# Six silus on ScalarE, and the second tile of tokens normalised by GpSimd and projected inside the step loop

## The chip, the cores and the metric

The kernel runs on all eight cores of one Trainium2 chip. Each core takes four of the 32 batches, and no core talks to another. The time of a run is the device time of the slowest core, in microseconds (us). The profile is one execution on the slowest core, core 7.

## The reference

For `x` of 32 batches x 256 tokens x 128 channels the reference returns `x + attention(xn) + ffn(xn)`, where `xn` is the layer norm of `x` (no gain or offset).

```
xn   = (x - mean) / sqrt(var + 1e-5)
q, k = rope(xn Wq' + bq), rope(xn Wk' + bk)      # 16 heads of 8
v    = xn Wv' + bv
attn = softmax(q k' / sqrt(8)) v  Wo' + bo
s    = sigmoid(xn Wr');  top-4 of 32 experts, taken from the best 2 of 4 groups; weights scaled to 2.5
ffn  = sum over chosen experts  w_e * down_e(silu(gate_e xn) * up_e xn)  + a shared expert of the same form
```

Every expert is computed for every token and weighted by zero where it was not chosen.

## The kernel before, in words

A core has 1024 tokens, in two tiles of 512. An expert is 64 wide, so two of them make one 128x128 product: 16 pairs and the shared expert are 17 "kinds", and with two tiles there are 34 numbers `m` (tile 0 is `m` 0 to 16). Matrix products that need more than one rounded pass are split: `product` makes three matmuls of two rounded parts (`xs[0]`, `xs[1]` of the tokens; two parts of each weight). The first part is rounded by ScalarE, the rest is subtracted by GpSimd (weights) or VectorE (tokens).

Ahead of the loop comes a prologue. TensorE multiplies zeros to stay busy (`warm`). `statistics` and `scales` on VectorE make mean and reciprocal root of both tiles at once; `normalise` is shared by ScalarE and VectorE (`OWN`); `turn_x(i)` transposes tile `i`, `keep_x(i)` (ScalarE) and `rest_x(i)` (VectorE) split it. `project(0, n)` makes q and k of tile 0, `rope` turns them (VectorE), `round_qk` and `rest_qk` split them. `values_in` makes v and the router logits of all eight blocks of 128 tokens, and `values_out` reads them with a tanh (for the sigmoid) and a copy.

Then follows a loop over steps `s` from -4. `half(s)` gives the number `q` of a half step of the experts, or nothing in a step listed in `PAUSES`: an even `q` is `gate(q/2)`, an odd one `up(q/2)`. Around these each engine does what the step lists name, in the order in which it is written in the loop:

- TensorE: `select_late`, gate or up, `select_first` (q at `FIRST_SELECTS`), `project_late` (q and k of tile 1, at `PROJECT_STEPS`), `warm` at `FILL_STEPS`, `maxima(s/2)` at even steps (scores for the row maxima), `scores` from step 9 at odd steps, the turns of `turns_at`, `down`, `values`, `turn_max`.
- ScalarE: `keep_late_selected`, the gate's function, `keep_selected`, `keep_late`, `round_qk`, `exponentials`, reads of `misc_bank`, `keep_max`, `split_expert`.
- VectorE: seven parts of `route(0, ...)` in steps -4 to 2, `gated` or `times_up`, `maxima`, the late routing.
- GpSimd: `rope_late`, `rest_qk(1, ...)`, `weighted`, `split_expert`, parts of the late routing.
- SyncE's DMA queue: `spread_heads` (q rows to their places), `spread` (weights of experts), `load_experts(2)` behind `spread(2)` and `spread(3)`, which wait for the last `rest_qk`.

The silu of a gate is made in two instructions: `tanh(m)` on ScalarE from PSUM, then `gated(m)` on VectorE, (tanh + 1) x gate. `times_up(m)` multiplies by half of the up product. `gate(m)` waits for `a_done` of `gated(m-1)`, since it writes the same bank. ScalarE's table is loaded for Sqrt, and once more for Tanh ahead of the loop.

Of the kernel before, what the change touches and what calls it, by code (L numbers as in the profile page):

```python
# [13 lines left out]
P = 128  # L14
# [39 lines left out]

LAG = 9
# [3 lines left out]
PAUSES = (-1, 1, 2, 54, 55, 65)  # L59
# [18 lines left out]
CHAIN = 10  # L78
WEIGHT_LAG = 5
# [3 lines left out]
W_STEPS = (2, 31)  # L83
SELECT_STEPS = (11, 13, 16, 18)
SPREAD_STEP = 3
# [3 lines left out]
WD_STEPS = (23, 25, 27, 30)  # L89
# [31 lines left out]
def program(nc, x, moe_w, attn_w, wo_w, biases, router_b, table, select, out):  # L121
# [58 lines left out]
    LOGITS_IN = [-(-NA * (i + 1) // 3) for i in range(NT)]  # L180
# [22 lines left out]
    with ExitStack() as stack:  # L203
# [13 lines left out]
        XB, VB = (GB, UB), (YB, MB, UB)  # L217
# [19 lines left out]
        unused = sb("unused", [P, 1])  # L237
        shift = sb("shift", [P, NTB])
# [5 lines left out]
        xn = chain[:, 0:2, :].rearrange("p t (a c) -> p (t a) c", a=NA)  # L244
# [71 lines left out]
        xn_done = [sem(f"xn_done{n}") for n in range(NT)]  # L316
# [69 lines left out]
        OWN = (((0,), (1, 2, 3)), ((4, 5), (6, 7)))  # L386
# [4 lines left out]
        def _(sp):  # L391
# [49 lines left out]
            sp.dma_start(batches(x_all[:, 0:NA, :]), blocks_of(x_rows, 0, T)).then_inc(x_in[0], 16)  # L441
# [41 lines left out]
        def _(pe):  # L483
# [16 lines left out]
            def turn_x(i):  # L500
                wait(pe, xn_done[0], i + 1)
                wait(pe, xn_done[1], i + 1)
                for a in range(NA):
                    last = pe.transpose(XB[i][:, a * P:(a + 1) * P], xn[:, i * NA + a, :], ident)
                last.then_inc(xt_done, 1)

            def values_in(i):

                pe.wait_ge(x2_done, i + 1)
                for a in range(i * NA, (i + 1) * NA):  # L510
                    x1, x2 = x_cols(a * P, a * P + P)
                    w1, w2 = wa_cols(WV, D + E)
                    c = (a % 3) * (D + E)
                    last = product(VB[a // 3][:, c:c + D + E], x1, x2, w1, w2)
                    if a % 3 == 2 or a == NTB - 1:
                        last.then_inc(logit_done, 1)
# [13 lines left out]
            def project_late(col):  # L530

                x1, x2 = x_cols(T, 2 * T)
                w1, w2 = wa_cols(col * D, D)
                wait(pe, late_done, col)
# [4 lines left out]
            def misc_free(use):  # L539

                wait(pe, misc_used, misc[use])
                before = sum(step_of["out", c] < step_of[use] for c in range(AU // 2))
# [100 lines left out]
            def values(u):  # L643
                b, g = divmod(u, GROUPS)
                if u == 0:
                    pe.wait_ge(v_ready, 3)
                    pe.wait_ge(v_ones, 1)
                if u % 2 == 0:
# [47 lines left out]
            def gate(m):  # L696
                wait(pe, a_done, m)
                first(m, 0, GB, g_done)

            def up(m):  # L700
                if m == 0:
                    pe.wait_ge(v_ready, 3)
# [28 lines left out]
            for n in range(NT):  # L731
                pe.wait_ge(x_in[n], 16)
# [7 lines left out]
            turn_x(1)  # L740
# [6 lines left out]
            for s in STEPS:  # L747
# [30 lines left out]
        def _(act):  # L778
# [13 lines left out]
            def normalise(i):  # L792
                act.wait_ge(shift_done, 1)
                for a in OWN[i][0]:
                    last = act.activation(xn[:, a, :], x_all[:, a, :], ACT.Identity, scale=rstd[:, a:a + 1], bias=shift[:, a:a + 1])
# [42 lines left out]
            def values_out(n):  # L838

                a, k = 3 * n, min(3, NTB - 3 * n)  # L840
                act.wait_ge(logit_done, n + 1)
                src = VB[n][:, 0:k * (D + E)].rearrange("p (a c) -> p a c", a=k)
# [25 lines left out]
            def tanh(m):  # L868
# [5 lines left out]
                if m < 2:  # L874
# [494 lines left out]
```

## Time and profile before

| | us |
|---|---|
| median of 3 runs | 176.47 (175.91 to 178.35) |
| profiled execution | 175.83 |
| its span on core 7 | 174.3 |
| spans of the eight cores | 171.3 to 174.3 |
| busy of the span: TensorE / VectorE / ScalarE / GpSimd | 162.8 / 109.3 / 99.8 / 97.3 |

The profiled execution takes 1.5 us more than the span of its slowest core, for what lies ahead of the first and behind the last instruction. Times below are counted from the start of the span. In a row of a timeline or chain the first number is the start, the second the length; a bracket at the end names the idle time ahead of it and what ended it.

### The profile page before, as it was taken

To read this page: it belongs to the slowest core of one execution; us is meant where nothing else is said; L and a number is where in the kernel's file an instruction comes from. 1 tells how busy PE (TensorE), PEld (TensorE's weight loads), DVE (VectorE), ACT (ScalarE), POOL (GpSimd) and SP (SyncE) were. 2 spreads that over 40 slices of the span, in tenths; PEclk is the share of its full clock that TensorE was granted. 3 is DMA by queue.
4 is the path that set the end of the run, shared out by engine and by line. 5 is a ranking of instruction groups with operands and counts; after the bars stand their busy time and mean duration, and the time that the engine had idled before them with its cause. 6 is when DMAs were issued, how large, how long until landed. Compare 5 with 4: busy or idle time off the path is not lost.

```text
span 174.3 us, 3768 instructions; the slowest of 8 cores (171.3 to 174.3 us)
## 1 busy us (share of the span) xinstructions
PE 162.8 (93%) x982; PEld 111.7 (64%) x982; DVE 109.3 (63%) x245; ACT 99.8 (57%) x166; POOL 97.3 (56%) x93
## 2 busy tenths in 40 slices
PE   5959997999999989999989999999999999999993
PEld 5856875667464556557745786686677678667331
DVE  1275899798475577757655786677568667626012
ACT  0349893585764656466744666667565666466221
POOL 8508720788487054449790556735475274769700
PEclk9999999999999999999999999999999999999999
DMA  3966912175017991512204246130334122310001
GB/s 83 202 173 124 333 60 60 28 175 115 2 32 174 261 203 45 134 38 59 63 17 109 64 121 153 45 95 0 89 81 121 61 72 57 97 30 0 0 0 60
DMA packets 9988, 15.84 MB, mean 91 GB/s; under 512 B 1584, under 2 KB 4528, under 8 KB 9840
## 3 DMA queue, kind: packets, MB, share of 16 engines
q1 hardware_dynamic: 8720, 14.59, 33.5%
q10 hardware_dynamic: 1248, 1.02, 2.4%
q8 instruction: 9, 0.15, 0.4%
q14 instruction: 11, 0.09, 0.2%
HBM read 13.31 MB, written 0.66 MB: 80 GB/s over the span
## 4 chain that ended last, share of the span: by engine, by line
PE 74%; DMA 9%; DVE 5%; ACT 3%; issue 3%; SPq 1%; POOL 1%; ACTq 0%; DVEq 0%; POOLq 0%
PE y_bank L727 8%; PE misc_bank L654 8%; PE max_banks L622 8%; PE score_banks L639 8%; DMA stage<-moe_w 5%; PE up_bank L490 5%; PE up_bank L492 4%; PE up_bank L491 4%; PE gate_bank L490 4%; DMA x_all<-x 4%; PE gate_bank L492 4%; PE gate_bank L491 4%; PE misc_bank L666 2%; PE y_bank L718 2%; PE y_bank L717 2%
## 5 line engine op out<-in xcount | busy, mean ns | idle before, releaser
L1297 DVE SCALAR_TENSOR_TENSOR chain<-chain,up_bank 128x512 f32<-128x512 f32 x34 | 23.4, 687 | 33.1 <-PE up_bank L492 32.3
L1045 POOL TENSOR_TENSOR chain<-chain,WB 128x512 f32<-128x512 f32 x32 | 40.8, 1283 | 0.0
L1258 DVE TENSOR_REDUCE MX<-max_banks 128x4 f32<-128x1024 f32 x32 | 39.0, 1218 | 0.4 <-PE max_banks L622 0.4
L1059 POOL TENSOR_TENSOR QS<-chain,QS 128x512 fp32r<-128x512 f32 x14 | 18.0, 1288 | 30.3 <-ACT QS L897 30.3
L859 ACT ACTIVATE PT<-score_banks 128x1024 f32<-128x1024 f32 x30 | 30.6, 1020 | 3.8 <-PE score_banks L639 3.8
L878 ACT ACTIVATE chain<-gate_bank 128x512 f32<-128x512 f32 x34 | 20.2, 595 | 15.2 <-PE gate_bank L492 14.9
L1291 DVE SCALAR_TENSOR_TENSOR chain<-chain,gate_bank 128x512 f32<-128x512 f32 x34 | 23.3, 686 | 7.1 <-ACT chain L878 6.0
L622 PEld LDWEIGHTS max_banks<-KS,QM 96*128 96x128 f32 x128 | 18.6, 189 | 4.9 <-issue 3.1
L622 PE MATMUL max_banks<-KS,QM 96*128 96x256 f32 x128 | 21.1, 287 | 0.0
L639 PE MATMUL score_banks<-QM,KS 97*128 97x512 f32 x60 | 19.1, 400 | 1.6 <-ACT KS L830 0.9
L727 PE MATMUL y_bank<-chain,wd 128*128 128x512 f32 x40 | 20.5, 597 | 0.0
L654 PE MATMUL misc_bank<-PT,V 128*9 128x256 f32 x256 | 16.8, 380 | 0.6 <-ACT wT L836 0.6
L490 PE MATMUL up_bank<-xs,wm 128*128 128x512 f32 x34 | 16.9, 496 | 0.0
L986 POOL TENSOR_TENSOR wm<-stage,wm 128x256 fp32r<-128x256 f32 x12 | 8.8, 733 | 12.6 <-ACT wm L786 12.6
L490 PE MATMUL gate_bank<-xs,wm 128*128 128x512 f32 x34 | 14.3, 422 | 0.0
L639 PEld LDWEIGHTS score_banks<-QM,KS 97*128 97x128 f32 x60 | 11.0, 189 | 5.1 <-issue 2.8
L654 PEld LDWEIGHTS misc_bank<-PT,V 128*9 128x9 f32 x256 | 5.5, 90 | 13.4 <-issue 10.0
L897 ACT ACTIVATE QS<-chain 128x512 fp32r<-128x512 f32 x14 | 8.8, 630 | 8.1 <-POOL chain L1045 4.4
L492 PE MATMUL up_bank<-xs,wm 128*128 128x512 f32 x34 | 13.4, 395 | 0.0
L492 PE MATMUL gate_bank<-xs,wm 128*128 128x512 f32 x34 | 13.4, 394 | 0.0
L491 PE MATMUL gate_bank<-xs,wm 128*128 128x512 f32 x34 | 13.4, 394 | 0.0
L491 PE MATMUL up_bank<-xs,wm 128*128 128x512 f32 x34 | 13.4, 394 | 0.0
(199 smaller groups left out, 267.8 us busy)
## 6 DMA issues: line engine op xcount, KB each, us to landing
WB<-wide SPq DMA_DIRECT2D x32, 256.0 KB, 4.3
stage<-moe_w SPq DMA_DIRECT2D x2, 768.0 KB, 8.9
QM<-QS SPq DMA_DIRECT2D x32, 48.0 KB
wd<-moe_w SPq DMA_DIRECT2D x1, 1088.0 KB, 11.2
WB<-moe_w SPq DMA_DIRECT2D x1, 640.0 KB, 10.6
y<-x_all SPq DMA_DIRECT2D x4, 128.0 KB, 1.7
PT<-attn_w SPq DMA_DIRECT2D x1, 336.0 KB, 7.4
x_all<-x SPq DMA_DIRECT2D x1, 256.0 KB, 6.5
```

The costliest lines, as they stand in the source:

```text
L490: pe.matmul(out, w1, x1, start=start, stop=False)
L491: pe.matmul(out, w2, x1, start=False, stop=False)
L492: return pe.matmul(out, w1, x2, start=False, stop=stop)
L622: last = pe.matmul(MXP[:, e * T + q * L:e * T + (q + 1) * L], QM[0:STACK, u % QM_SLOTS, 2 * hp + e, q * P:(q + 1) * P], KS[0:STACK, i, g, ...
L639: last = pe.matmul(score_bank(a)[:, kb * T:(kb + 1) * T], KS[0:ROWS, i, g, j * L + kb * P:j * L + (kb + 1) * P], QM[0:ROWS, u % QM_SLOTS, ...
L654: last = pe.matmul(MB[TILE * j:TILE * j + VW, (g % 2) * L:(g % 2 + 1) * L], V[:, b * QB + kb, GH * g + j, :], PT[:, (2 * u + j // 2) % 4, ...
L727: pe.matmul(YB[:, :], wd[:, e, :], chain[:, m % CHAIN, :], start=(e == 0), stop=(e == KINDS - 1)).then_inc(d_done, 1)
L859: act.activation(PT[:, a % 4, :], score_bank(a)[:, :], ACT.Exp, scale=1.0 / float(np.sqrt(np.float32(HD)))).then_inc(p_done, 1)
L1045: pool.tensor_tensor(chain[:, m % CHAIN, :], chain[:, m % CHAIN, :], WB[:, w % WIDE_SLOTS, r % 2, :], ALU.mult).then_inc(c_done, 1)
L1258: v.tensor_reduce(MX[:, u % 2, 2 * hp:2 * hp + 2, :], MXP[:, :].rearrange("p (h q c) -> p h q c", h=2, q=QB), AX.X, ALU.max, negate=True). ...
L1291: v.scalar_tensor_tensor(ch, ch, 1.0, GB[:, :], ALU.add, ALU.mult).then_inc(a_done, 1)
L1297: v.scalar_tensor_tensor(ch, ch, 0.5, UB[:, :], ALU.mult, ALU.mult).then_inc(b_done, 1)
```

## The change

1. `statistics`, `scales` and `normalise` ahead of the loop do tile 0 alone (columns `0:NA`). Its `x` comes as two halves of 128 KB, first on SyncE's and first on ScalarE's DMA queue; tile 1's 256 KB come fourth on ScalarE's queue. The order there is x half, small table, biases, x of tile 1, cos/sin table, selections, wo.
2. `statistics(1)` stays on VectorE, behind `rest_x(0)` and ahead of `rope`. The rest of tile 1's layer norm is a new function `normalise_late` on GpSimd, behind `rest_qk(0, 1)`, with the power -0.5 in place of root and reciprocal.
3. `turn_x(1)`, `keep_x(1)`, `rest_x(1)` go to step 1, `values_in` of tile 1 in two lots of two blocks to steps 2 and 3 (`TILE_STEPS`). Both use `y_bank`.
4. For `m` below 6 (`WHOLE`) ScalarE makes Silu in one instruction, `gated` does nothing, and the gate behind it waits for ScalarE (`t_done`). Silu's table is loaded where Tanh's was, and Exp's behind the sixth silu.
5. Step lists move: the experts start one step later and catch up by step 7; the late projections go from steps 1, 2, 6, 7 to 4, 5, 7, 8; the late selections from 11, 13, 16, 18 to 12, 14, 18, 20; the weights' turns from 2, 31 to 4, 30; one of three fills goes.

```diff
-PAUSES = (-1, 1, 2, 54, 55, 65)
+TILE_STEPS = (1, 2, 3)
+PAUSES = (-5, 1, 6, 54, 55, 68)
-FILL_STEPS = (-3, -2, -1)
-PROJECT_STEPS = (1, 2, 6, 7)
-ROUND_STEPS = (5, 12)
+FILL_STEPS = (-3, -2)
+PROJECT_STEPS = (4, 5, 7, 8)
+ROUND_STEPS = (8, 12)
+WHOLE = 6
+XN_LATE = 7
-W_STEPS = (2, 31)
-SELECT_STEPS = (11, 13, 16, 18)
-SPREAD_STEP = 3
+W_STEPS = (4, 30)
+SELECT_STEPS = (12, 14, 18, 20)
+SPREAD_STEP = 6
-WD_STEPS = (23, 25, 27, 30)
+WD_STEPS = (24, 26, 30, 31)
...
-        XB, VB = (GB, UB), (YB, MB, UB)
+        XB = (GB, YB)
+        LOTS = ((YB, 0, NA - 1), (MB, NA - 1, 1), (YB, NA, 2), (YB, NA + 2, 2))
...
-            sp.dma_start(batches(x_all[:, 0:NA, :]), blocks_of(x_rows, 0, T)).then_inc(x_in[0], 16)
+            sp.dma_start(batches(x_all[:, 0:QB, :]), blocks_of(x_rows, 0, L)).then_inc(x_in[0], 16)
...
             def gate(m):
-                wait(pe, a_done, m)
+                if m <= WHOLE:
+                    wait(pe, t_done, m)
+                else:
+                    pe.wait_ge(a_done, m - WHOLE)
                 first(m, 0, GB, g_done)
...
-            for n in range(NT):
-                pe.wait_ge(x_in[n], 16)
+            pe.wait_ge(x_in[0], 32)
...
             turn_x(0)
-            turn_x(1)
...
+                if s == TILE_STEPS[0]:
+                    turn_x(1)
+                if s in TILE_STEPS[1:]:
+                    values_in(NT + TILE_STEPS[1:].index(s))
...
+                if m < WHOLE:
+                    act.activation(chain[:, m % CHAIN, :], GB[:, :], ACT.Silu).then_inc(t_done, 1)
+                    if m == WHOLE - 1:
+                        act.activation(unused[:, :], var[:, 0:1], ACT.Exp)
+                    return
                 act.activation(chain[:, m % CHAIN, :], GB[:, :], ACT.Tanh, scale=0.5).then_inc(t_done, 1)
...
+            act.dma_start(batches(x_all[:, QB:NA, :]), blocks_of(x_rows, L, L)).then_inc(x_in[0], 16)
+            act.dma_start(tab[:, 0:C_COS], table[:, 0:C_COS]).then_inc(tab_in, 16)
+            act.dma_start(bias[:, :], biases).then_inc(bias_in, 16)
             act.dma_start(batches(x_all[:, NA:NTB, :]), blocks_of(x_rows, T, T)).then_inc(x_in[1], 16)
-            act.dma_start(tab[:, 0:C_COS], table[:, 0:C_COS]).then_inc(tab_in, 16)
             act.dma_start(tab[:, C_COS:], table[:, C_COS:]).then_inc(trig_in, 16)
-            act.dma_start(bias[:, :], biases).then_inc(bias_in, 16)
...
-            act.activation(unused[:, :], var[:, 0:1], ACT.Tanh)
+            act.activation(unused[:, :], var[:, 0:1], ACT.Silu)
...
+            def normalise_late():
+                t = slice(NA, NTB)
+                pool.wait_ge(halves_set, 1)
+                pool.wait_ge(stats_done, 2)
+                pool.tensor_tensor(var[:, t], stats[:, t, 2], stats[:, t, 5], ALU.add).then_inc(spread_late, 1)
+                pool.tensor_tensor(tmpa[:, t], stats[:, t, 1], stats[:, t, 4], ALU.subtract).then_inc(spread_late, 1)
+                pool.tensor_tensor(mean[:, t], stats[:, t, 1], stats[:, t, 4], ALU.add).then_inc(spread_late, 1)
+                pool.wait_ge(spread_late, 2)
+                pool.tensor_scalar(var[:, t], var[:, t], 1.0 / D, EPS, ALU.mult, ALU.add).then_inc(spread_late, 1)
+                pool.tensor_tensor(tmpa[:, t], tmpa[:, t], tmpa[:, t], ALU.mult).then_inc(spread_late, 1)
+                pool.wait_ge(spread_late, 3)
+                pool.tensor_scalar(mean[:, t], mean[:, t], 0.5, None, ALU.mult).then_inc(spread_late, 1)
+                pool.wait_ge(spread_late, 5)
+                pool.tensor_scalar(tmpa[:, t], tmpa[:, t], 0.25, None, ALU.mult).then_inc(spread_late, 1)
+                pool.wait_ge(spread_late, 7)
+                pool.tensor_tensor(var[:, t], var[:, t], tmpa[:, t], ALU.add).then_inc(spread_late, 1)
+                pool.wait_ge(spread_late, 8)
+                pool.tensor_tensor(rstd[:, t], var[:, t], halves[:, :], ALU.pow).then_inc(root_late, 1)
+                pool.wait_ge(root_late, 1)
+                for a in range(NA, NTB):
+                    last = pool.tensor_scalar(xn[1][:, a - NA, :], x_all[:, a, :], mean[:, a:a + 1], rstd[:, a:a + 1], ALU.subtract, ALU.mult)
+                last.then_inc(xn_late, 1)
...
             rest_qk(0, 1)
+            normalise_late()
...
             def gated(m):
+                if m < WHOLE:
+                    return
...
-            for i in range(NT):
-                statistics(i)
+            statistics(0)
             scales()
-            for i in range(NT):
-                normalise(i)
+            normalise(0)
             rest_x(0)
+            statistics(1)
...
+                if s == TILE_STEPS[0]:
+                    rest_x(1)
```

## Rows read from the trace of the kernel before

**Rows 1.** Busy time by stretch: length, then each engine's busy us, granted clock, DMA:
```profile
27.30:40.70 13.40, 11.99 (x61) 8.93 (x61) 11.47 (x25) 7.16 (x14) 8.52 (x9) 1.00 0.47 104
...
66.00:174.30 108.30, 104.36 (x652) 69.60 (x650) 64.82 (x106) 60.37 (x99) 60.85 (x54) 1.00 0.25 64
```

**Rows 2.** The chain that ended last, 0 to 80 us: start, length, what:
```profile
1.05 6.46 DMA x_all<-x
...
13.06 0.51 PE gate_bank L504 x4
...
13.65 0.61 ACT xs L800
...
17.92 0.11 PE y_bank L492
...
27.32 0.71 PE max_banks L622 x4
...
40.24 0.23 PE gate_bank L491
...
40.70 0.48 PE score_banks L639 x2
...
52.64 9.56 DMA stage<-moe_w
...
63.85 0.70 PE score_banks L639 x2
```

**Rows 3.** Timeline of TensorE in the prologue, the three sizes of `warm`:
```profile
1.93 5.82 PE L486 MATMUL misc_bank<-V 128*128 128x128 f32 x32 [1.93 <-DVE V L1299]
...
8.10 1.35 PE L486 MATMUL misc_bank<-V 128*128 128x128 f32 x10 [0.35 <-DMA x_all<-x]
...
10.47 0.91 PE L486 MATMUL misc_bank<-V 128*128 128x128 f32 x6 [1.02 <-DVE var L1119]
```

**Rows 4.** DMA issues of the whole span, to landing:
```profile
y<-x_all SPq DMA_DIRECT2D x4, 128.0 KB, 1.7
```

**Rows 5.** Timeline of VectorE in the prologue:
```profile
7.61 1.65 DVE L1108 BATCH_NORM_STATS2 stats<-x_all 128x6 f32<-128x128 f32 x8 [5.82 <-DMA x_all<-x]
...
15.79 0.75 DVE L1144 SCALAR_TENSOR_TENSOR chain<-max_banks,bias,tab 128x512 f32<-128x512 f32 x1 [0.74 <-PE max_banks L528]
...
17.95 0.68 DVE L1134 TENSOR_TENSOR xs<-up_bank,xs 128x512 fp32r<-128x512 f32 x1
...
20.47 0.69 DVE L1146 TENSOR_TENSOR chain<-score_banks,chain 128x512 f32<-128x512 f32 x1 [0.52 <-DVE score_banks L1144]
```

**Rows 6.** Timeline of ScalarE, a table load and a kept selection:
```profile
16.22 1.28 ACT L927 ACT_TABLE_LOAD   x1
...
25.06 1.11 ACT L821 ACTIVATE KS<-max_banks,tab 128x1024 fp32r<-128x1024 f32 x1
```

**Rows 7.** ScalarE's groups by line: count, busy us and mean ns, idle ahead:
```profile
L859 ACT ACTIVATE PT<-score_banks 128x1024 f32<-128x1024 f32 x30 | 30.6, 1020 | 3.8 <-PE score_banks L639 3.8
L878 ACT ACTIVATE chain<-gate_bank 128x512 f32<-128x512 f32 x34 | 20.2, 595 | 15.2 <-PE gate_bank L492 14.9
```

**Rows 8.** Timeline of GpSimd, 20 to 53 us:
```profile
20.27 0.30 POOL L996 TENSOR_SCALAR sc<-sc 128x128 f32<-128x128 f32 x1
20.78 0.46 POOL L999 TENSOR_TENSOR sfc<-sc,rbias 128x128 f32<-128x128 f32 x1 [0.21 <-POOL sc L996]
22.03 1.29 POOL L991 TENSOR_TENSOR qk<-chain,qk 128x512 fp32r<-128x512 f32 x1 [0.80 <-ACT qk L809]
...
52.26 0.22 POOL L1019 TENSOR_TENSOR gs<-top 128x16 f32<-128x16 f32 x1
```

**Rows 9.** TensorE's waits, 40 to 175 us: total, times, longest:
```profile
PE score_banks L639 <- ACT KS L830: 0.9, 1, 0.9
PE score_banks L639 <- ACT QS L832: 0.7, 2, 0.4
PE misc_bank L654 <- ACT wT L836: 0.6, 1, 0.6
```

More of the change, by code:

```diff
@@ L178, in score_bank @@
         return MXP if a in (AP - 3, AP - 1) else SCP
-    LOGITS_IN = [-(-NA * (i + 1) // 3) for i in range(NT)]
+    LOGITS_IN = [2 * (i + 1) for i in range(NT)]
     def expert_split_at(q):
@@ L243, in program @@
         chain = sb("chain", [P, CHAIN, T])
-        xn = chain[:, 0:2, :].rearrange("p t (a c) -> p (t a) c", a=NA)
+        xn = [chain[:, n, :].rearrange("p (a c) -> p a c", a=NA) for n in (0, XN_LATE)]
         ropesum = (chain[:, CHAIN - 2, :], chain[:, CHAIN - 1, :])
@@ L315, in program @@
         shift_done = sem("shift_done")
-        xn_done = [sem(f"xn_done{n}") for n in range(NT)]
+        xn_done = [sem(f"xn_done{n}") for n in range(2)]
+        xn_late = sem("xn_late")
+        halves_set = sem("halves_set")
+        root_late = sem("root_late")
+        spread_late = sem("spread_late")
         xt_done = sem("xt_done")
@@ L500, in turn_x, with values_in @@
             def turn_x(i):
-                wait(pe, xn_done[0], i + 1)
-                wait(pe, xn_done[1], i + 1)
+                if i:
+                    pe.wait_ge(xn_late, 1)
+                    pe.wait_ge(v_ready, 2)
+                else:
+                    for n in range(2):
+                        pe.wait_ge(xn_done[n], 1)
                 for a in range(NA):
-                    last = pe.transpose(XB[i][:, a * P:(a + 1) * P], xn[:, i * NA + a, :], ident)
+                    last = pe.transpose(XB[i][:, a * P:(a + 1) * P], xn[i][:, a, :], ident)
                 last.then_inc(xt_done, 1)
-            def values_in(i):
-                pe.wait_ge(x2_done, i + 1)
-                for a in range(i * NA, (i + 1) * NA):
+            def values_in(n):
+                bank, a0, k = LOTS[n]
+                pe.wait_ge(x2_done, n // 2 + 1)
+                if n >= 2:
+                    pe.wait_ge(v_ready, n)
+                for a in range(a0, a0 + k):
                     x1, x2 = x_cols(a * P, a * P + P)
                     w1, w2 = wa_cols(WV, D + E)
[L513 to L516, printed above, removed]
+                    c = (a - a0) * (D + E)
+                    last = product(bank[:, c:c + D + E], x1, x2, w1, w2)
+                last.then_inc(logit_done, 1)
             def project(i, n):
@@ L930, in _ @@
             round_qk(0, 0)
-            act.wait_ge(v_clear, 1)
-            for n in range(3):
+            for n in range(2):
                 values_out(n)
@@ L945, in _ @@
                         keep_selected(FIRST_SELECTS.index(q), f)
+                if s == TILE_STEPS[0]:
+                    keep_x(1)
+                if s in TILE_STEPS[1:]:
+                    values_out(NT + TILE_STEPS[1:].index(s))
                 if s in PROJECT_STEPS:
@@ L1136, in _, with rope, rope_sum @@
             tiled = lambda ap: ap.rearrange("p (b l) -> p b l", b=NB)
-            def rope(n):
-                for swapped, tabl in enumerate((cos, sin)):
-                    col = 2 * n + swapped
-                    place = QKB[col][:, :] if swapped else ropesum[n]
-                    v.wait_ge(proj_done, col + 1)
-                    v.scalar_tensor_tensor(tiled(place), tiled(QKB[col][:, :]), bias[:, col:col + 1], tabl, ALU.add, ALU.mult).then_inc(rope_done, 1)
+            def rope(n, swapped):
+                tabl = (cos, sin)[swapped]
+                col = 2 * n + swapped
+                place = QKB[col][:, :] if swapped else ropesum[n]
+                v.wait_ge(proj_done, col + 1)
+                v.scalar_tensor_tensor(tiled(place), tiled(QKB[col][:, :]), bias[:, col:col + 1], tabl, ALU.add, ALU.mult).then_inc(rope_done, 1)
+            def rope_sum(n):
                 v.wait_ge(rope_done, 2 * (n + 1))
@@ L1294, in times_up @@
                 v.wait_ge(u_done, m + 1)
-                v.wait_ge(a_done, m + 1)
+                if m < WHOLE:
+                    v.wait_ge(t_done, m + 1)
+                else:
+                    v.wait_ge(a_done, m + 1 - WHOLE)
                 ch = chain[:, m % CHAIN, :]
-                v.scalar_tensor_tensor(ch, ch, 0.5, UB[:, :], ALU.mult, ALU.mult).then_inc(b_done, 1)
+                v.scalar_tensor_tensor(ch, ch, 1.0 if m < WHOLE else 0.5, UB[:, :], ALU.mult, ALU.mult).then_inc(b_done, 1)
             v.memset(V[:, 0:NA, :, :], 0.0).then_inc(v_first, 1)
-            for i in range(NT):
-                statistics(i)
+            statistics(0)
             scales()
-            for i in range(NT):
-                normalise(i)
+            normalise(0)
             rest_x(0)
+            statistics(1)
             v.wait_ge(trig_in, 16)
             v.wait_ge(bias_in, 16)
-            rope(0)
-            rest_x(1)
-            rope(1)
+            for n in range(2):
+                for swapped in range(2):
+                    rope(n, swapped)
+                rope_sum(n)
             v.wait_ge(v_clear, 1)
```

62 lines of the change are left out of this document (36 added, 26 removed).

## The prediction

> **What bounds the kernel now.** First the busy time by stretch: from 66 us to the end TensorE is busy 104.4 of 108.3 us at a granted clock of 1.00 [rows 1]. There the change hardly alters TensorE's work, so whatever lead is won ahead of 66 us is kept to the end, except where a wait eats it. From 27.3 to 40.7 us TensorE is busy 11.99 of 13.40 us and VectorE 11.47 [rows 1]: both are full, and they wait for each other. The second view is the chain that ended last [rows 2]. It begins with the landing of `x` at 7.51 us, goes through VectorE's statistics to the first transpose (`turn_x(0)`, 13.06), then to the first maxima (27.32), the first `scores` (40.70) and, through the landing of the third chunk of experts at 62.2, to the sixth `scores` (63.85). I follow the change from one of these points to the next. The third view is TensorE's list of waits [rows 9].
>
> **Up to the first transpose.** Two things leave VectorE's path. Four of the eight statistics do, half of 1.65 = 0.83 us [rows 5]; the small operations of `scales` keep their number, and I take their time as unchanged. And the statistics start when 256 KB have landed, no longer 512 KB. How much earlier that is, no row shows. A 128 KB store alone lands in 1.7 us [rows 4], so a half issued at 1.05 lands no earlier than 2.75; and not later than now, 7.51 [rows 2]. I take the middle, 5.1, as half of what was waited for is gone. VectorE's part from the start of the statistics to the transpose is 13.06 - 7.61 = 5.45 now, 4.62 after: 9.7. But TensorE comes to the transpose through its own warm matmuls: 1.93 + 5.82 = 7.75, then 1.35 + 0.91 + 0.91 [rows 3], so not before 10.9. TensorE sets it as long as `x` lands before 6.3. First transpose at 10.9, a lead of 2.1; at the other bound (7.51) it is 12.2, a lead of 0.8.
>
> **From there to the first maxima.** The transpose of tile 1 goes, but it stood beside ScalarE's 0.61 us copy of tile 0, for which the projection waits [rows 2]; it gains nothing. `statistics(1)` (0.83) goes to where VectorE sits idle 0.74 ahead of the first rope [rows 5]; I charge 0.2. `rest_x(1)`, 0.68 [rows 5], leaves the middle of the ropes. So the last sum of the ropes, which ends 20.47 + 0.69 = 21.16 now, 8.1 behind the transpose, comes 7.6 behind it, at 18.5. TensorE also loses 12 of 24 value matmuls of 0.11 each [rows 2], 1.3 us, but it has to wait for that sum anyway. From 18.5 ScalarE is the chain: rounding the second pair and the first silu at 0.6 each (a silu priced as the tanh, 0.595 [rows 7]), and two kept selections of at most 1.11 [rows 6], to 21.9. Meanwhile TensorE does the first selections (0.5), two fills, the first up and the second gate (0.23 a matmul [rows 2], 0.7 a product), to 22.0. Then the second silu and two more kept selections, 0.6 + 2.2, give the first maxima at 25.0. That `gated` is gone saves VectorE 0.69 here, and the two fills ahead of the second gate use it up. This stretch is 14.1 us against 27.32 - 13.06 = 14.3; the lead is 2.3.
>
> **From the maxima to the first scores.** GpSimd starts `normalise_late` when `rest_qk(0, 1)`, 1.29 us [rows 8], ends at 20.5. It is 13 instructions: nine small ones at 0.22, six gaps of 0.21 behind the waits on itself, four of 128x128 at 0.30 [rows 8], 2.0 + 1.3 + 1.2 = 4.5 us. A power is not in the trace; the bounds are zero (an ordinary small operation would be hidden) and the whole function at twice that, 9 us; I take 4.5, since twelve of thirteen are of forms that the rows show. Tile 1 is ready at 25.0, TensorE comes from the maxima at 25.5: no wait. Queued behind the transpose on TensorE is everything else. Transpose 0.51, `keep_x` 0.61 [rows 2], `rest_x` 0.68 [rows 5]: the values of step 2 can start at 27.5, with only the third gate (0.7) as cover, so 0.8 of TensorE is lost. The moved work itself, 0.51 + 1.34, now lies here in full. The late routing parts 6 and 7 stand ahead of the second maxima's reduction: 0.3. Against that, VectorE loses four instructions of 0.69 in this stretch, and TensorE's losses now, 13.4 - 12.0 = 1.4 by the busy row and more by the spacing of its matmuls (I count 2.6, since products spaced at 0.7 are drawn longer than they are), shrink to 1.5 with the two named. 13.4 - 2.6 + 1.85 + 1.5 = 14.2: scores at 39.2, a lead of 1.5.
>
> **From the scores to step 20.** Behind the sixth silu ScalarE loads Exp's table, 1.28 [rows 6], and runs a dummy, 0.2. Queued behind it is the first exponential (1.02 [rows 7]), for which the second scores wait: 0.6 + 1.5 + 1.0 + 0.1 = 3.2 us behind the sixth gate, while TensorE has scores, up, maxima and a gate, 2.35: 0.85 lost. The late selections, now in even steps, wait for one more exponential (0.5 and 0.4), but the scores behind them no longer wait, which took 0.7 [rows 9] and some 0.5 of selections that stood still. Together 0.5 worse, a lead of 1.0 before the third chunk. Its DMA is issued when `rest_qk(1, 1)` in step 12 has let `spread(2)` and `spread(3)` go; I put this 1.5 ahead, so it lands at 62.2 - 1.5 = 60.7 [rows 2], ScalarE splits an expert (0.4) and keeps the third selection (1.1), and the sixth scores come at 62.4, 1.45 ahead, with one selection (0.7) still owed. The 0.9 that TensorE waits there now [rows 9] stays. Lead at step 20: 0.75.
>
> By the Trainium skill, ScalarE: Activation LUTs, What ACT_TABLE_LOAD costs, a switch takes 2.66 us with its drain; by that the scores would stand still 1.4 longer and the lead be gone. The rows show the load alone, 1.28, and I follow them.
>
> **The end.** The turn of tile 1's weights moves from step 31 to 30, out of the step whose values wait 0.6 for its reading [rows 9]: 0.6 gained, between zero and that if GpSimd's last routing step is then late. Pause, split and spread steps that move give TensorE the same work in another order; nothing. Sum: 0.75 + 0.6 = 1.35. Span 174.3 to 172.95, profiled execution 175.83 to 174.5, median 176.47 to **175.1**.
>
> **The rivals.**
> *The early lead is kept.* The 2.3 at the first maxima survive if `rest_x(1)` is covered, the exponentials don't hold up the scores, and the chunk lands with its wait hidden. VectorE's lighter load speaks for it (it loses 4.1 us in six `gated`), the row of the chunk against it. 2.3 + 0.9 + 0.6 = 3.8 less: 172.7.
> *`x` lands no sooner.* The first transpose at 12.2 in place of 10.9; of these 1.3 all are lost: 176.4. For it: `x` took 6.46 us [rows 2], much longer than its share of a busy queue would suggest; against it, less stands in front.
> *GpSimd is late* (slower than before). If `normalise_late` takes over 5.0 us, TensorE stops in step 1, one for one, since its queue is in order. At twice the price (29.5 instead of 25.0) the stop is 4.0: 175.1 + 4.0 = 179.1. For it: a 128x512 subtraction takes 1.29 there and 0.68 on VectorE [rows 5, 8], and the power is unknown; against it, the 0.30 of the 128x128 form [rows 8]. The Trainium skill, GPSIMD Engine Reference, opening section, calls this engine wrong for elementwise work, with VectorE some twice as fast; the subtraction agrees, the 128x128 form does not.
> *Silu and tanh do not share a table.* The values' tanh stands between the silus, so four more loads would come, 5.1 us, of which I count three in the chain: 175.1 + 3.9 = 179.0. The one load at 16.22 serves both tanh and exp for the rest of the run [rows 6, 7], so a table holds several functions; whether silu's holds tanh no row shows. The Trainium skill, ScalarE: Activation LUTs, Table sets: the hidden batching unit, tells to batch by set and counts a load for each change; here that would be this case.
>
> **How the numbers follow.** Forecast 0.45; lead kept 0.20; `x` no sooner 0.15; GpSimd late 0.12; tables 0.08. The forecast's own range is 173.8 to 176.4 (the waits of steps 9 to 20 are good to some 1.3). The range 172.0 to 178.0 leaves out the lower quarter of the lead that is kept (0.05) and the upper part of the last two cases (0.15). 2%, about what a measurement of this kernel can tell from no change, is 3.5 us: faster needs under 172.9, slower over 180.0. Faster: half of the lead kept and a little of the forecast, 0.16; slower: a third of the last two, 0.06; within: 0.78.
>
> **What the profile after would show.** The first transpose near 10.9 with no idle ahead of it (step one); maxima near 25.0 behind a kept selection; `turn_x(1)` right behind the first maxima and not waiting for GpSimd; a wait of the first lot of tile 1's values for `rest_x`; three table loads, and a wait of the second scores for the first exponential; a wait of the sixth scores for a kept selection behind the chunk's landing; none of the values for `wT`. The forecast is wrong if `turn_x(1)` waits, if there are more than three loads, or if the statistics start after 6.3.

## The result, and the profile after

The changed kernel takes 182.35 us (median of four runs, 181.43 to 183.56), the kernel before 176.19 (median of four): a ratio of 1.037 [1.033, 1.041]. That is slower, where 175.1 and "no change" were forecast, and above the range. In some executions of any of these kernels a whole die runs at a lower clock, or the time lies well above the rest; the times of such executions and the cores of such a die are left out of every number below, which leaves a few experiments with one or two runs.

First the list of cores of the changed kernel (span, mean granted clock of TensorE). Three of eight:

```profile
core 3: 174.4 us, clock 1.000
...
core 4: 176.2 us, clock 0.981
...
core 7: 180.4 us, clock 0.972
```

Before, all eight had 0.996 or more and 171.3 to 174.3 us. Now only core 3 keeps its clock, and on that core the kernel takes 174.4 us for 171.5 before. So there are two losses: about 3 us at full clock, and 2 to 6 more where the clock goes. A core with a mean clock of at least 0.995 is called a full-clock core below. Over the four runs the changed kernel has 4 of them, with a median span of 174.55, and 28 others, with one of 178.6. In a later comparison the kernel before has 159 full-clock cores of 176, with a median of 172.0, and 17 others, with one of 173.8.

Where the loss at full clock lies, the busy times of core 3 show. The stretches go from the first transpose to the first maxima, the first scores, the seventh scores and the end; columns are those of [rows 1]. After:

```profile
10.69:24.87 14.18, 11.65 (x71) 8.21 (x69) 11.13 (x56) 11.05 (x18) 11.45 (x18) 1.00 0.58 173
24.87:40.97 16.10, 13.57 (x76) 10.67 (x76) 9.35 (x19) 7.88 (x19) 7.55 (x9) 1.00 0.18 46
40.97:67.96 26.99, 25.11 (x138) 15.58 (x137) 16.33 (x40) 18.52 (x29) 17.46 (x22) 1.00 0.60 145
67.96:174.40 106.44, 102.60 (x643) 68.25 (x642) 63.89 (x105) 60.27 (x97) 60.06 (x53) 1.00 0.24 64
```

Core 3 before, second and last stretch:

```profile
25.29:38.48 13.19, 11.76 (x60) 8.76 (x60) 11.25 (x25) 7.17 (x14) 8.33 (x9) 1.00 0.47 109
...
65.05:171.50 106.45, 102.54 (x643) 68.24 (x641) 63.92 (x105) 59.72 (x97) 60.88 (x54) 1.00 0.24 64
```

The last stretch is unchanged, the third 0.4 longer (26.57 before), the first 0.2 shorter (14.34 before). The second is 16.10 in place of 13.19. Of these 2.9 us, 13.57 - 11.76 = 1.8 are work moved onto TensorE, and 1.1 are more idle time. Three of core 3's waits between 20 and 60 us name it (in total, times, longest):

```profile
...
PE y_bank L517 <- POOL chain L1047: 1.2, 1, 1.2
PE y_bank L499 <- DVE xs L1194: 1.0, 1, 1.0
PE score_banks L656 <- ACT PT L883: 1.0, 1, 1.0
...
```

The first two lie in the second stretch: `turn_x(1)` for GpSimd's normalisation, the first values of tile 1 for `rest_x(1)`. The third is the exponential behind the load of Exp's table, in the third stretch. GpSimd's timeline on core 7 (start, length, operation) has the cause of the first, and answers to [rows 8]:

```profile
19.38 1.29 POOL L1025 TENSOR_TENSOR qk<-chain,qk 128x512 fp32r<-128x512 f32 x1
20.63 0.20 POOL L1031 TENSOR_TENSOR var<-stats 128x4 f32<-128x4 f32 x1
...
22.67 1.04 POOL L1044 TENSOR_TENSOR rstd<-var,halves 128x4 f32<-128x4 f32 x1
23.89 3.14 POOL L1047 TENSOR_SCALAR chain<-x_all,mean,rstd 128x128 f32<-128x128 f32 x4 [0.18 <-POOL rstd L1044]
```

`normalise_late` runs from 20.63 to 27.03: 6.4 us. The power takes 1.04; each of the four 128x128 instructions takes 0.8, not the 0.30 of the same shape in [rows 8], which has constants where these have a mean and a root for each partition. TensorE on core 7 behind it:

```profile
25.34 0.71 PE L639 MATMUL max_banks<-KS,QM 96*128 96x256 f32 x4 [1.46 <-ACT KS L843]
27.28 0.73 PE L517 MATMUL y_bank<-tab,chain 128*128 128x128 f32 x4 [1.24 <-POOL chain L1047]
...
29.75 0.47 PE L499 MATMUL y_bank<-wa,xs 128*128 128x160 f32 x1 [0.46 <-DVE xs L1194]
```

There are three waits, of 1.46, 1.24 and 0.46 us, which end within 4.5 us of each other, with the maxima between the first two and the transposes and a gate between the last two. And then, in core 7's busy time by stretch, the granted clock (the seventh number, behind TensorE, its loads, VectorE, ScalarE and GpSimd):

```profile
26.00:28.00 2.00, 0.76 (x6) 0.75 (x6) 1.23 (x1) 0.00 (x0) 1.03 (x2) 0.92 0.19 51
28.00:30.00 2.00, 1.54 (x5) 0.75 (x4) 1.19 (x5) 1.19 (x2) 0.00 (x0) 0.50 0.09 25
30.00:35.00 5.00, 5.00 (x22) 4.67 (x23) 2.88 (x9) 1.04 (x5) 0.73 (x1) 0.55 0.00 0
35.00:40.00 5.00, 4.96 (x28) 3.65 (x27) 2.38 (x3) 3.03 (x7) 1.93 (x3) 1.00 0.06 14
```

The clock falls to 0.50, 1.2 GHz, at about 27.7 us, 0.4 behind the second wait (on cores 2 and 6 within it). It stays there to about 34.5 us, though TensorE is busy all the time from 29.75 on, and returns to 1.00, 2.4 GHz. So the stretch from maxima to scores is 18.4 us on core 7, 2.3 more than on core 3. Core 7 loses the clock again at 66 to 72 us, where the sixth scores wait 1.7 for the third chunk.

Last, the prologue of core 7: ScalarE, VectorE, TensorE.

```profile
2.47 0.47 ACTq L942 DMA_DIRECT2D x_all<-x  x1
2.97 1.25 ACTq L943 DMA_DIRECT2D tab<-table  x1
4.25 1.09 ACTq L944 DMA_DIRECT2D PT<-select  x1
5.37 1.81 ACTq L945 DMA_DIRECT2D woT<-wo_w  x1
7.28 1.28 ACT L947 ACT_TABLE_LOAD   x1 [7.28 <-issue]
...
8.68 0.19 ACT L950 ACTIVATE tmpb<-var 128x4 f32<-128x4 f32 x1
...
4.63 0.87 DVE L1167 BATCH_NORM_STATS2 stats<-x_all 128x6 f32<-128x128 f32 x4 [2.84 <-DMA x_all<-x]
...
8.97 0.18 DVE L1181 RECIPROCAL rstd<-tmpb 128x4 f32<-128x4 f32 x1 [2.39 <-ACT tmpb L950]
...
1.95 8.10 PE L495 MATMUL misc_bank<-V 128*128 128x128 f32 x48 [1.95 <-DVE V L1366]
10.36 0.91 PE L495 MATMUL misc_bank<-V 128*128 128x128 f32 x6 [0.32 <-DVE shift L1185]
11.13 0.63 PE L517 MATMUL gate_bank<-tab,chain 128*128 128x128 f32 x4
```

The half of `x` does land early: the statistics start at 4.63 in place of 7.61 [rows 5]. But ScalarE is issuing DMAs to 7.2, the last three in 1.1 to 1.8 us each, and loads the root's table only then; VectorE waits 2.39 for the root. TensorE's own warm matmuls end at 10.05 in any case. The 3 us of earlier data become a first transpose at 11.13.

### The profile page after: what moved, and what is told of

Its sections match the earlier page's. It is cut to its first block, busy times and chain, and to the rows that moved or that the text cites. A ratio compares the mean times of both kernels' runs of the same rounds, so it can differ in the third digit from the quotient of the medians.

```text
span 180.4 us, 3792 instructions; the slowest of 8 cores (174.4 to 180.4 us)
## 1 busy us (share of the span) xinstructions
PE 166.5 (92%) x976; PEld 114.2 (63%) x976; DVE 105.0 (58%) x237; ACT 100.4 (56%) x168; POOL 103.1 (57%) x107
## 4 chain that ended last, share of the span: by engine, by line
PE 67%; DMA 9%; ACT 5%; POOL 5%; issue 5%; DVE 3%; SPq 2%; ACTq 1%; DVEq 0%; POOLq 0%
PE y_bank L747 9%; PE misc_bank L673 8%; PE max_banks L639 7%; PE score_banks L656 7%; DMA stage<-moe_w 6%; PE up_bank L499 4%; DMA PT<-attn_w 4%; PE up_bank L501 3%; PE up_bank L500 3%; PE gate_bank L499 3%; PE gate_bank L501 3%; PE gate_bank L500 3%; PE y_bank L737 2%; PE misc_bank L685 2%; PE y_bank L740 2%
## 5 line engine op out<-in xcount | busy, mean ns | idle before, releaser
L1116 POOL TENSOR_TENSOR QS<-chain,QS 128x512 fp32r<-128x512 f32 x14 | 18.0, 1288 | 25.5 <-ACT QS L928 24.2
L909 ACT ACTIVATE chain<-gate_bank 128x512 f32<-128x512 f32 x28 | 16.6, 594 | 12.5 <-PE gate_bank L501 12.5
L639 PEld LDWEIGHTS max_banks<-KS,QM 96*128 96x128 f32 x128 | 19.2, 193 | 6.0 <-issue 4.1
L1355 DVE SCALAR_TENSOR_TENSOR chain<-chain,gate_bank 128x512 f32<-128x512 f32 x28 | 19.2, 686 | 5.8 <-ACT chain L909 5.4
L747 PE MATMUL y_bank<-chain,wd 128*128 128x512 f32 x40 | 21.4, 621 | 0.0
```

Of the source, the lines that this page charges most:

```text
L639: last = pe.matmul(MXP[:, e * T + q * L:e * T + (q + 1) * L], QM[0:STACK, u % QM_SLOTS, 2 * hp + e, q * P:(q + 1) * P], KS[0:STACK, i, g, ...
L747: pe.matmul(YB[:, :], wd[:, e, :], chain[:, m % CHAIN, :], start=(e == 0), stop=(e == KINDS - 1)).then_inc(d_done, 1)
L1355: v.scalar_tensor_tensor(ch, ch, 1.0, GB[:, :], ALU.add, ALU.mult).then_inc(a_done, 1)
```

## The experiments

Theories after this: (G) GpSimd's late normalisation and the work moved behind the first maxima cost the 3 us at full clock; (C) the waits there cost the clock, and that the rest. Rivals: (S) the silus and the third table load, (L) the step lists.

**Fills for the waits.** Six dummy matmuls in each of steps 0 and 1 of the changed kernel.

```diff
-FILL_STEPS = (-3, -2)
+FILL_STEPS = (-3, -2, 0, 1)
...
-                    warm(FILL, YB, ident)
+                    warm(FILL if s < 0 else 2 * FILL, YB, ident)
```

> The changed kernel with two more fills of six warm matmuls, in steps 0 and 1, where TensorE waits for the kept selections (1.5 us idle) and for tile 1's normalised tokens (1.2 us idle). Theory clock: the idle stretch from 24 to 30 us is what halves the granted clock (0.50 from 28 to 34.5 us); with the fills it reads 1.00 on all cores from 20 to 40 us and the time falls by 3 to 4.5 us, to 178 to 179.5. Theory GpSimd alone: the transpose of tile 1 still starts at 27.3 and the time stays within 1 us of 182.4.

181.43 us, in one run. Core 0, 24 to 36 us (in the changed kernel that core stood at 0.72 in this window):

```profile
24.00:36.00 12.00, 10.69 (x69) 8.78 (x68) 7.25 (x17) 5.21 (x13) 3.87 (x6) 1.00 0.08 21
```

Cores 0 to 5 all stand at 1.00 from 22 to 60 us, so without the idle time the clock stays: the waits did cost it there. Of 28 cores, 22 now have full clock, for 4 of 32. But their median is 175.7, more than 174.55: the stretch from maxima to scores is 16.1 to 16.3, since the fill of step 1 comes on top of the wait. And the clock can go later. The 3 to 4.5 us that were expected did not come: the one run lies within those of the changed kernel.

**The four normalising instructions on VectorE,** in step 0, with the small ones left on GpSimd.

```diff
-                for a in range(NA, NTB):
-                    last = pool.tensor_scalar(xn[1][:, a - NA, :], x_all[:, a, :], mean[:, a:a + 1], rstd[:, a:a + 1], ALU.subtract, ALU.mult)
-                last.then_inc(xn_late, 1)
...
+                if s == TILE_STEPS[0] - 1:
+                    v.wait_ge(root_late, 1)
+                    for a in range(NA, NTB):
+                        last = v.tensor_scalar(xn[1][:, a - NA, :], x_all[:, a, :], mean[:, a:a + 1], rstd[:, a:a + 1], ALU.subtract, ALU.mult)
+                    last.then_inc(xn_late, 1)
```

> The changed kernel with the last four instructions of the late normalisation (0.8 us each on GpSimd) moved to VectorE, in step 0 ahead of the first reduction of maxima (0.27 us each). Theory GpSimd: the transpose of tile 1 starts at 26.3, not 27.3, and the time falls by 1.0 for that; if the shorter idle stretch also keeps the clock, by 4 to 5, to 178. Theory clock alone: the wait for the kept selections (1.5 us) is enough to lose the clock, most cores still show 0.50 near 28 to 34 us, and the time stays at 181 to 182.

178.65 us, in one run. On core 4 TensorE's waits between 20 and 48 us are now:

```profile
PE y_bank L499 <- DVE xs L1190: 1.0, 1, 1.0
...
PE y_bank L517 <- DVE chain L1392: 0.3, 1, 0.3
```

The wait for tile 1 fell from 1.2 to 0.3, and the stretch from 16.1 to 15.1 to 15.3 on the cores that keep the clock. So of the loss that G names, GpSimd's price is 0.9 us. Cores 0 and 2 still fell to 0.50 between 26 and 34 us.

**Both:** the two edits above together.

> Both edits in one kernel. If clock and GpSimd add up: granted clock 1.00 from 20 to 40 us, first scores near 39.5 to 40, time 177 to 178. If the late table load, the later splits and the third chunk's landing cost as much as the early lead is worth, it ends at 176.5 or above all the same. Under 175 would say that the schedule behind step 9 loses nothing.

178.9 us, in one run. All cores stand at 1.00 from 22 to 60 us, but the second fill keeps the stretch at 16.1, and the full-clock cores at 175.3 (14 of 24).

**The kernel before without its fills,** to see what they are worth there.

```diff
-FILL_STEPS = (-3, -2, -1)
+FILL_STEPS = ()
```

> The kernel before with no fills at all in steps -3 to -1 (nine warm matmuls less), nothing else. Theory clock: some cores show 0.50 in the stretch 24 to 40 us and the time rises by 1.5 to 4 us, to 178 to 180. Rival: the fills only stand in waits, clock 1.00, time 176.2 or up to 0.5 lower.

A ratio of 1.002 [0.998, 1.007]. Core 3, 24 to 36 us:

```profile
24.00:36.00 12.00, 9.76 (x38) 7.35 (x37) 8.62 (x33) 5.11 (x9) 3.93 (x4) 0.72 0.18 36
```

The kernel before loses its clock too without fills (46 of 88 cores keep it, at 172.0; the others have 174.0), and the whole time comes out the same. So C is no property of the change alone. What the fills save on those cores does not show in the time of the slowest core; why, no run shows.

**The changed kernel without silus.**

```diff
-WHOLE = 6
+WHOLE = 0
...
-            act.activation(unused[:, :], var[:, 0:1], ACT.Silu)
+            act.activation(unused[:, :], var[:, 0:1], ACT.Tanh)
```

> The changed kernel with no whole silus (WHOLE 0: tanh on ScalarE and the gate's product on VectorE for all 34, Tanh's table where Silu's was, no third load). Theory silus cost: the wait of the second scores for the first exponential (0.9 us) and the 0.3 us behind it go, first to seventh scores 26 us in place of 27 at full clock, 1 us less on cores with equal clock. Theory silus pay: VectorE has 4.1 us more to do around the first maxima, the second gate comes 0.7 later, maxima and scores come 0.7 to 2 us later, the time is the same or worse. The loss of the clock between 26 and 35 us stays by both.

182.86 us, in one run. The second scores come 2.7 us behind the first, for 3.4, so the load costs 0.75; but the maxima come 15 us or more behind the first transposes, for 14.2 on most cores, since VectorE has `gated` back. On the three cores that keep the clock from 26 us on, the stretch from maxima to scores takes 15.7 to 16.0 us. TensorE comes to tile 1 later there and waits 0.3 or nothing for GpSimd, but 0.8 for VectorE's maxima. Nothing in it lays the loss on S.

**The kernel before with silus:** six Silu and the load of Exp behind them, nothing else.

```diff
+WHOLE = 6
...
+                if m < WHOLE:
+                    act.activation(chain[:, m % CHAIN, :], GB[:, :], ACT.Silu).then_inc(t_done, 1)
+                    if m == WHOLE - 1:
+                        act.activation(unused[:, :], var[:, 0:1], ACT.Exp)
+                    return
```

> The kernel before with the six silus and the third table load alone, nothing else of the change. Theory silus pay: VectorE, busy 11.5 of 13.4 us between first maxima and scores, loses 4.1 us, that stretch falls from 13.2 to 12 us, the load gives back 0.9: 0.3 to 1 us less than before. Theory silus cost: the stretch stays at 13.2, scores one to seven take 1.2 to 1.5 longer: 177.5 to 178.

179.28 us, a ratio of 1.019 [1.011, 1.028]. Core 3 from maxima to scores:

```profile
24.49:37.64 13.15, 11.85 (x59) 8.74 (x60) 9.33 (x19) 7.17 (x14) 8.32 (x9) 1.00 0.45 108
```

TensorE's longest wait for ScalarE behind the first scores, on core 7:

```profile
PE score_banks L579 <- ACT PT L863: 1.6, 1, 1.6
```

VectorE's busy time in this stretch falls from 11.25 to 9.33, and the stretch stays at 13.1 to 13.2. To relieve VectorE is worth nothing in that order. Behind the first scores the selections of step 11 wait for the exponential (1.6), the second scores come 5.4 us behind the first in place of 3.9, and 21 of 28 cores drop their clock (174.9 for 172.4).

**Normalisation on VectorE, and one fill, in step 0:** as with both, but without the fill of step 1.

```diff
-FILL_STEPS = (-3, -2, 0, 1)
+FILL_STEPS = (-3, -2, 0)
```

> The changed kernel with the four normalising instructions on VectorE and one fill of six in step 0 alone, behind the wait for the kept selections (the fill in step 1 of the earlier kernel lasted longer than the wait: first maxima to first scores took 16.1 there and 15.2 without). If idle TensorE is what loses the clock: 1.00 from 20 to 40 us on undisturbed cores, maxima to scores 15.2 on all cores, 177.5 to 178.5. If the remaining wait for rest_x (1.0 us) is enough to lose it: some cores at 17.5 again, 179 to 180.

180.14 and 178.08 us, a ratio of 1.021 [1.008, 1.033]; full-clock cores 174.55 (12 of 16); the stretch 15.15 to 15.3 on all eight cores, at 1.00 from 22 to 60 us. The drops that are left lie at the wait for the third chunk.

**The same without silus** (the diff of silus above)**, and tile 1's values behind the second maxima.**

```diff
-                if s in TILE_STEPS[1:]:
-                    values_in(NT + TILE_STEPS[1:].index(s))
                 if s % 2 == 0 and 0 <= s // 2 < AP:
                     maxima(s // 2)
+                if s in TILE_STEPS[1:]:
+                    values_in(NT + TILE_STEPS[1:].index(s))
```

> As the kernel with the normalising on VectorE and the fill in step 0, and besides no whole silus and in step 2 the values of tile 1 behind the second maxima (0.5 us of cover for rest_x). If silus cost and cover counts: maxima to scores 14.7, first to seventh scores 26, time 175.5 to 176.5, no better than before by more than 1. If the silus pay it is slower than the kernel with them.

There is no time of a whole run. In the profile the stretch is 16.2 to 16.4 us, the full-clock cores have 175.6 (8 of 24): no gain. The version without silus and with the earlier root, further below, has the values in their old place and the same stretch, so the values behind the maxima gained nothing there.

**The later step lists alone,** on the kernel before.

```diff
-PAUSES = (-1, 1, 2, 54, 55, 65)
+PAUSES = (-1, 1, 2, 54, 55, 68)
-W_STEPS = (2, 31)
-SELECT_STEPS = (11, 13, 16, 18)
-WD_STEPS = (23, 25, 27, 30)
+W_STEPS = (2, 30)
+SELECT_STEPS = (12, 14, 18, 20)
+WD_STEPS = (24, 26, 30, 31)
```

> The kernel before, with only the later step lists of the change (W_STEPS, SELECT_STEPS, WD_STEPS and the last pause). If the lists are worth what the prediction gave them, 0.6 us: 175.6 at 176.2 for the kernel before. If the wait that they remove only uncovers the next one, as the changed kernel's trace suggests (0.1 to 0.2 us): no difference. If they cost part of the loss: 177 or more, with the stretch from the seventh step of scores to the end longer than 106.4 us on a core at full clock.

174.2 us at 175.4 for the kernel before: 0.992 [0.988, 0.996], full-clock cores 171.3 (88 of 96) for 172.0. These lists are no cause of the loss; they are a gain, and this version beats both kernels. The lists that the moved work brings with it (late projections, spread, first pauses) were not run alone. Core 0 in the last stretch:

```profile
66.43:171.90 105.47, 102.35 (x643) 68.35 (x642) 63.94 (x105) 60.04 (x97) 60.01 (x53) 1.00 0.25 65
```

That is 1.0 less than in the two kernels, and the wait for `wT` (0.6 in [rows 9]) is gone. Ahead of it the sixth scores of this core wait 1.5 for the third chunk, for 1.2 on the same core of the kernel before, so part of the gain may be eaten there.

**An earlier root,** on the kernel with normalisation and fill in step 0: the table load and the root ahead of three DMA issues, 8 warms in place of 16.

```diff
-WARM = 16
+WARM = 8
...
-            act.dma_start(tab[:, C_COS:], table[:, C_COS:]).then_inc(trig_in, 16)
-            act.dma_start(sel_raw, select).then_inc(sel_in, 16)
-            act.dma_start(woT[:, :], wo_w).then_inc(wo_in, 16)
             act.wait_ge(v_first, 1)
             act.activation(unused[:, :], V[:, 0, 0, 0:1], ACT.Sqrt)
+            act.dma_start(tab[:, C_COS:], table[:, C_COS:]).then_inc(trig_in, 16)
             act.wait_ge(var_done, 1)
             act.wait_ge(var_done, 1)
             act.activation(tmpb[:, 0:NA], var[:, 0:NA], ACT.Sqrt).then_inc(root_done, 1)
+            act.dma_start(sel_raw, select).then_inc(sel_in, 16)
+            act.dma_start(woT[:, :], wo_w).then_inc(wo_in, 16)
```

> The changed kernel with its normalisation of the second tile on VectorE and six fills in step 0, and now ScalarE takes its first square root ahead of the DMA issues of the tables, the selection and wo, and TensorE warms 8 times in place of 16. Theory (the early x was eaten by ScalarE's DMA issues and by TensorE's own warms): the square root's table load starts at about 5 us in place of 7.3, the first transposes at about 9.5 us in place of 10.7, and the maxima of step 0 at about 23.8 in place of 24.9 on a core at full clock; the stretch from there to the first scores stays at 15.2, the time falls by about 1 us against the same kernel without this edit (178.1). Rival (the first projections wait for wq and wk, or for VectorE's ropes, anyway): the maxima stay at 24.9 and the time at 178. Second rival: fewer warms leave TensorE at the lower granted clock when the first projections start, and the maxima come later.

A ratio of 1.010 [1.006, 1.015] to the kernel before; full-clock cores 173.1 (53 of 72) for 174.55 without this edit. ScalarE, then TensorE, on core 1:

```profile
3.02 1.28 ACT L944 ACT_TABLE_LOAD   x1 [3.02 <-issue]
...
6.72 0.21 ACT L948 ACTIVATE tmpb<-var 128x4 f32<-128x4 f32 x1 [2.20 <-DVE var L1175]
...
8.41 0.91 PE L495 MATMUL misc_bank<-V 128*128 128x128 f32 x6 [0.79 <-DVE shift L1181]
9.19 0.63 PE L517 MATMUL gate_bank<-tab,chain 128*128 128x128 f32 x4
...
23.53 0.71 PE L639 MATMUL max_banks<-KS,QM 96*128 96x256 f32 x4
24.50 0.63 PE L517 MATMUL y_bank<-tab,chain 128*128 128x128 f32 x4 [0.26 <-DVE chain L1392]
```

The load comes at 3.0, the first transposes at 9.2 to 10.3 us, the maxima at 23.5 to 26.4, median 24.2: 0.7 earlier than in the run without this edit (24.9), where 1.1 was expected. The clock is 1.00 from 24 to 36 us on all cores. On cores 3 and 7 it falls earlier (0.72 in 18 to 24 and in 12 to 18 us), and theirs are the last maxima, 26.4 and 25.2. The changed kernel has such a core too, with all its warms (core 5, 0.50 in 14 to 16 us), so whether the fewer warms cost these two the clock, as the second rival has it, stays open. Busy time of core 1, second to last stretch:

```profile
23.53:38.66 15.13, 13.59 (x76) 10.70 (x76) 10.08 (x22) 7.90 (x19) 6.20 (x7) 1.00 0.18 50
38.66:66.19 27.53, 25.36 (x139) 15.50 (x137) 16.36 (x40) 18.55 (x29) 17.11 (x21) 1.00 0.59 142
66.19:172.20 106.01, 102.51 (x643) 68.13 (x642) 63.90 (x105) 60.13 (x97) 60.06 (x53) 1.00 0.23 64
```

The maxima of the kernel before come at 26.2 (median of its cores). So a lead of 1.9 is won, and the stretch behind it takes 15.1 - 13.2 = 1.9 back: this is the moved work, 13.59 - 11.76 = 1.8 of TensorE. The third stretch, with the Exp load, is 1.0 longer than before.

**The same without silus:** on the version with the earlier root, `WHOLE = 0` and Tanh's table, as in the diff above.

> The kernel with the early square root, the fills and the normalisation of the second tile on VectorE, now without the six silus: all tanh, one table for it and the exponentials. If the silus and the third table load cost what they cost the kernel before (179.3 at 176.2): 174 to 175, below the kernel before. If they are neutral, as the changed kernel without them suggested: 178, with the maxima of step 0 about 0.7 us later (VectorE has the first gates back) and the second scores 0.7 us sooner.

178.73 and 180.95 us, a ratio of 1.026 [1.011, 1.042], slower than either theory had it, with 9 of 32 cores at full clock (173.6). Core 2 from maxima to scores:

```profile
26.81:43.19 16.38, 13.94 (x76) 10.69 (x77) 11.94 (x26) 7.97 (x19) 6.57 (x7) 1.00 0.18 46
```

A wait of its TensorE ahead of the maxima, in the timeline:

```profile
22.85 0.47 PE L499 MATMUL gate_bank<-xs,wm 128*128 128x512 f32 x1 [0.58 <-DVE chain L1351]
```

With `gated` back VectorE is busy 11.94 us of the stretch, which grows from 15.1 to 16.4, and the gates wait for it. In this order, with tile 1's normalisation on VectorE, the silus are worth more (1.3) than their table load costs (0.75). The two time intervals overlap, so that is shown in the stretch and not in the whole time.

**Lists and silus,** on the kernel before: the two diffs above together.

> The kernel before with the later step lists, as in the run that came out at 0.992 of the kernel before, and with the six silus and the Exp load on top. If the silus cost what they cost alone (a ratio of 1.019 to the kernel before): 178. If the later selection steps make room for the Exp load: 174.6 to 175.5, with the clock at 1.00 from 36 us on.

A ratio of 1.002 [0.998, 1.006], between what the two theories had, against 0.992 of the lists alone; full-clock cores 172.2 (69 of 76) for 171.3. The second scores come 3.4 us behind the first for 2.7. So the later selections do make room for the Exp load and the clock stays, but the load's 0.75 is paid for nothing.

## Why the prediction was wrong

**The step that failed** is "From the maxima to the first scores": 14.2 predicted; 16.1 at full clock, 18.4 on the slowest core. Two of its terms failed, and one was missing.

- *TensorE's idle time.* The sum takes 2.6 of idle time out of the stretch and lets it "shrink to 1.5". The busy rows have only 1.4 to take out (13.40 - 11.99 in [rows 1], 13.19 - 11.76 on core 3), and 2.5 came back: 2.2 of it the two waits for tile 1, of which the sum has 0.8. So 13.19 - 1.43 + 1.81 of moved work + 2.53 = 16.1. The other losses did shrink, from 1.4 to 0.3, but only in part for the reason that I gave, the lighter VectorE. TensorE's waits in this stretch on core 3 of the kernel before:

```profile
PE y_bank L535 <- ACT WB L814: 0.9, 1, 0.9
PE max_banks L661 <- DVE MX L1258: 0.5, 2, 0.3
```

  The longer one is for ScalarE's reading of a late projection, which the change moved to later steps; of the other, for VectorE's maxima, 0.2 is left. Silus alone took 1.9 us off VectorE here and left the stretch at 13.2. They pay where TensorE waits for VectorE: that wait for the maxima is 0.8 in the changed kernel without silus, and with the earlier root they are worth 1.3.
- *The price of GpSimd.* 4.5 predicted, 6.4 measured: the four large instructions at 0.8 for 0.30, the power at 1.04 for 0.22; the other eight and the gaps took 0.8 less than I gave them. I had priced a form by its shape, and counted the four among the forms that the rows show. The rival "GpSimd is late" has the mechanism, and its threshold of 5.0 holds: 6.4 - 5.0 = 1.4, and TensorE waits 1.24. On VectorE the four take 1.11 together (0.28 each). The opening section of the Trainium skill's GPSIMD Engine Reference, which my prediction weighed against the 0.30, calls the engine wrong for elementwise work and VectorE some twice as fast; for this form the trace agrees, with a factor of 2.8.
- *`rest_x`'s wait*, 0.8 predicted, 1.0 measured, was right.
- *The clock.* No term and no rival had it: I took 1.00 from [rows 1] as given, in a stretch to which I added waits of TensorE. With fills in the waits the clock stays at 1.00 there, so these waits are the cause. On the cores that lose it, the stretch is 2.3 us longer (core 7 against core 3). With what follows, the wait for the third chunk and a second drop there, the median core of this kind is 4 us slower (178.6 for 174.55). As the time is that of the slowest of eight cores, this is by subtraction the larger part of the 6 us. No run shows fills alone winning it back in the whole time: with them, too, cores drop at the third chunk (core 4 of the version with one fill and the normalisation on VectorE stands at 0.50 from 66 to 72 us).

**Up to the first maxima** the times came out (11.13 for 10.9, 25.34 for 25.0), but the lead did not. I took 2.1 us from core 7, which had its `x` late [rows 2]. On the eight cores of the kernel before, the first transposes come at 10.1 to 12.9 us, median 11.6; after, median 10.8. So 0.8 was there to be won, 1.2 at the maxima. I had named TensorE's warms as the bound, but not ScalarE's DMA issues, which on core 7 end 2.2 later and hold back the table load behind them (7.28 for 5.07). That 10.9 came out is in part luck: VectorE's way from the start of its statistics to the transpose took 6.5 us for the 4.62 in the sum, so it set the time, and not the warms; it came out at 0.2 behind their bound by chance. With both out of the way the maxima come another 0.7 earlier.

**From the scores to step 20.** The stall behind the Exp load was right (0.85 predicted, 0.9 to 1.0 measured). The third chunk's DMA, which I put 1.5 earlier, by the lead at the first scores, is issued at 56.06 on core 7, 3.4 later than before. It follows the first scores by 12.4 us, and by 11.9 before [rows 2]: the link held to half a microsecond, and the lead that it was to carry was not there. On core 3 the part from the first to the seventh scores grew by 0.4, where I had 0.75. On core 7 it grew by 3.2 (27.2 to 30.4), with 1.7 of waiting for the chunk in place of 0.9, and the clock at 0.72 from 66 to 72 us. In the chain of the changed kernel, start, length:

```profile
56.06 10.10 DMA stage<-moe_w
...
67.80 0.70 PE score_banks L656 x2
```

**The end.** 0.6 predicted for the lists; alone they gave a ratio of 0.992, and 0.7 us at full clock. In the changed kernel the wait for `wT` is gone, and yet its last stretch is as long as before (106.44 and 106.45); what took the gain back there was not tried.

**The tables.** Silu and tanh share one: three loads in all, of 1.28 us each. So the rival of the tables is out. By the Trainium skill, ScalarE: Activation LUTs, What ACT_TABLE_LOAD costs, a switch with its drain takes 2.66 us. The trace does not agree: on core 3 the sixth silu ends at 41.85, the load starts at 41.87 and the next instruction at 43.16, and the cost in the path was 0.75.

## What to carry to other kernels

Take out of a stretch no more idle time than its busy row shows. Price an instruction that changes its engine by its whole form, per-partition operands against constants included, and by the slowest row when none has the form. Work moved out of a stretch where an engine waits into one where it is full costs its whole length there, and a relieved neighbour pays nothing unless somebody waits for it: in the version with the earlier root the first maxima came 1.9 us sooner, and the stretch behind them took 1.9 longer. Read a point of time on all cores before taking a lead from the slowest, and charge each new wait of TensorE with the clock that may go with it.

## What the runs showed of the hardware

- GpSimd: a 128x128 instruction with two constants took 0.30 us, one with a mean and a root for each partition 0.8; a power of 128x4 took 1.04, other small operations 0.20 to 0.27.
- On core 7 of the changed kernel the granted clock stood at 0.50 from about 27.7 to 34.5 us, though TensorE was busy without a gap from 29.75 on.
- A DMA issue on ScalarE took 0.41 to 0.48 us for the first four and, from core to core, 0.53 to 2.83 for the next three (changed kernel); issued later, the last two of these took 0.33 and 0.45 (core 1 of the version with the earlier root).
